# A split-fp32 adaLN/FFN kernel: one load queue in order of use, and F's first part 240 columns wide

## The chip, the cores and the metric

One core of one Trainium2 chip runs the whole program. The metric is the device time of one execution in microseconds; before the change the median of three runs is 77.58 us (77.48 to 77.68).

## The reference, cut to what matters

Eight batches of 128 tokens (1024 tokens) with 512 features. Two layers, each a dense product plus a mixture of eight rank-16 adapters:

```python
# layer 1: W (512x512), Wr (8x512), A (8x16x512), B (8x512x16)
base   = x @ W.T
logits = x @ Wr.T + 5.0 * one_hot(itok)            # per batch
topw, topi = top_k(logits, 2); gates = scatter(softmax(topw), topi)
y = base + 2.0 * einsum('bter,bte,eor->bto', x @ A, gates, B)
# layer 2: W_base (512x512), b_base, W_gate (8x512), W_thr, b_thr, A2, B2
p = softmax(y @ W_gate.T); thr = sigmoid(y @ W_thr.T + b_thr) / 8
w = relu(p - thr); w = w / (sum(w) or 1)
out = x + y @ W_base.T + b_base + 2.0 * einsum('ner,ne,eor->no', y @ A2, w, B2)
```

All tensors are float32.

## The kernel before, in words

**The algebra.** Layer 2 is linear in y apart from its gates, so the kernel never forms `x @ W.T`. It builds a matrix F on the chip. F has, for each of the 512 features of x (K = 4 blocks of 128), 786 columns: 136 of layer 1 (`M1`: A and Wr), 138 "narrow" ones of layer 2 (A2, W_gate, W_thr and a column of padding, carried through W), and 512 "wide" ones (W_base carried through W, plus the identity, for the residual x). The last two groups are `W.T @ M2T`, 650 columns, with the four 128-row blocks q = 0 to 3 of W's outputs as the contraction. The same M2T times B of layer 1 gives G, which carries the first layer's adapters through the second layer.

**Precision.** TensorE multiplies in fp32r. Each operand is split in two, a high part (a cast to fp32r) and a low part (the rest, by a subtraction), and each product is three passes: high by high, high by low, low by high. ScalarE makes the high parts of M2T, x and F, VectorE the high part of W and all low parts of these.

**Parts.** The 650 columns of `W.T @ M2T` don't fit a PSUM bank of 512, so they are two parts (`CUT`, `PART`, lines 58 and 59), 324 and 326 columns wide. Four feature blocks k by two parts fill all eight PSUM banks (`F_BANK`, line 134).

**Order of TensorE** (from line 319). Seven warm-up matmuls on zeros (line 333, wait for a VectorE memset); eight identity passes (`f_identity`, line 341), which put the residual's identity into the banks and wait for `shifted_ident`, which VectorE clears and GpSimd fills; then F (`f_pass`, line 336, helper line 338), for each q eight high-by-high passes (four k by two parts) and 16 passes with a low operand: 96 in all. Then `x_narrow` (line 372) for tiles 0 to 3 (12 passes of 274 columns each), the product G (24 passes, one half per part), `x_narrow` for tiles 4 to 7, and from there the wide products `out_x` with the transposes, gates and adapter products of both layers between them. TensorE's order is written out by hand; semaphores tie it to the others.

**Loads.** Before, SP issues both parts of M2T q=0, then W q and M2T q for q = 1 to 3, then x chunk 0, M1T, x chunks 1 to 3 (two tiles of 128 tokens each) and the rest (lines 182 to 195). ACT's queue issues the two halves of W q=0 (line 239) ahead of the load of the activation table.

**ScalarE** (from line 246) casts the parts of M2T for all q, then the four x chunks with M1T after the first (line 253), and then copies F's parts out of PSUM (`f_part`), between them the `xn` tiles that `x_narrow` made. **VectorE** (from line 520) clears `zeros` and `shifted_ident`, then for q=0 casts both halves of W, subtracts M2T part 0, W whole, M2T part 1; the same for q = 1 to 3 with W whole; then `x_low` and `f_low` (helper `minus`, line 512) and the chains of small operations of the gates.

Of the kernel before, what the change touches and what calls it, by code (L numbers as in the profile page):

```python
# [30 lines left out]
BF16 = mybir.dt.bfloat16  # L31
I32 = mybir.dt.int32

P = 128
# [4 lines left out]
EXP_FINITE = 87.0  # L39
WARM_UP = 7  # L40


def adaln_ffn_kernel(nc, xT, itok, W, M1T, M2T, B1, B2T, b_base, b_thr, out):
    CHUNKS, _, K, CT = xT.shape
# [12 lines left out]
    NF = NX + O  # L57
    CUT = (N2 + O) // 4 * 2
    PART = [(0, CUT), (CUT, N2 + O)]
# [7 lines left out]
    with ctx:  # L67
        def sb(name, shape, dt=F32):
            return ctx.enter_context(nc.sbuf_tensor(name, shape, dt))

        def sem(name):
# [13 lines left out]

        zeros = sb("zeros", [P, P], BF16)
        ident = sb("ident", [P, P])
# [71 lines left out]

        zeros_set, w_hi, w_lo, m2_lo, m1_lo, x_lo, f_lo, g_lo, hg_lo, hw_lo = map(sem, (  # L160
            "zeros_set", "w_hi", "w_lo", "m2_lo", "m1_lo", "x_lo", "f_lo", "g_lo", "hg_lo", "hw_lo"))
        gap_set, hg_set, y2_set, shift_set, hw_set, out_set, step_done = map(sem, (
# [18 lines left out]
        def _(sp):  # L181
            for i, (a, b) in enumerate(PART):
                sp.dma_start(M2T_sb[:, 0, a:b], M2T[:, 0, a:b]).then_inc(ld_m2_part[i], 16)
            for q in range(1, Q):
                sp.dma_start(W_sb[:, q, :], W[:, q, :]).then_inc(ld_w[q - 1], 16)
                sp.dma_start(M2T_sb[:, q, :], M2T[:, q, :]).then_inc(ld_m2[q - 1], 16)
# [50 lines left out]
        def _(act):  # L237
            for h, (a, b) in enumerate(W_HALF):
                act.dma_start(W_sb[:, 0, a:b], W[:, 0, a:b]).then_inc(ld_w_half[h], 16)  # L239
            nc.scalar.preload_act_table(ACT.Exp)  # L240

            def copy(dst, src):

                return nc.scalar.copy(dst, src)  # L244

            for q in range(Q):
                for i, (a, b) in enumerate(PART):
# [4 lines left out]
                    copy(M2T_hi[:, q, a:b], M2T_sb[:, q, a:b]).then_inc(m2_hi, 1)  # L252
            for c in range(CHUNKS):
                act.wait_ge(ld_x[c], 16)
                copy(xT_hi[:, :, chunk_tok(c)], xT_sb[:, :, chunk_tok(c)]).then_inc(x_hi, 1)
                if c == 0:
                    act.wait_ge(ld_m1, 16)
                    copy(F_hi[:, :, 0:N1], M1T_sb[:, :, :]).then_inc(m1_hi, 1)

# [6 lines left out]
            for k in range(K):  # L266
                f_part(0, k)

            def xn_copy(t):

                act.wait_ge(xn_mm, t + 1)
                copy(xn[:, t, :], bank[XN_BANK[t % 2]][:, 0:NX]).then_inc(xn_sc, 1)
# [24 lines left out]
            for t in range(GROUP):  # L297
                f_part(1, t)
                xn_copy(t)
            exp_gap(0)  # L300

# [17 lines left out]
        def _(pe):  # L319
# [10 lines left out]

            pe.wait_ge(zeros_set, 1)
            for _ in range(WARM_UP):
                nc.tensor.matmul(bank[0][:, 0:P], zeros[:, :], zeros[:, :], start=True, stop=True)

# [17 lines left out]

            for q in range(Q):

                for i in range(2):
                    pe.wait_ge(m2_hi, 2 * q + i + 1)
                    for k in range(K):
                        if i == 0 and q == 0 and k * P in (a for a, _ in W_HALF):
                            pe.wait_ge(w_hi, 1 + k * P * 2 // D)
                        elif i == 0 and k == 0:  # L360
                            pe.wait_ge(w_hi, q + 2)
                        f_pass(q, k, i, W_hi, M2T_hi)
                pe.wait_ge(w_lo, q + 1)
                for i in range(2):
                    pe.wait_ge(m2_lo, 2 * q + i + 1)
                    for k in range(K):
                        f_pass(q, k, i, W_hi, M2T_lo)
                        mm = f_pass(q, k, i, W_lo, M2T_hi, last=q == Q - 1)
                        if q == Q - 1:
                            mm.then_inc(f_mm, 1)  # L370
# [130 lines left out]
        def _(dve):  # L501
# [17 lines left out]

            nc.vector.memset(zeros[:, :], 0.0).then_inc(zeros_set, 1)  # L520
            nc.vector.memset(shifted_ident[:, :], 0.0).then_inc(shifted_zero, 1)
            for q in range(Q):
                if q == 0:
                    for h, (a, b) in enumerate(W_HALF):
                        dve.wait_ge(ld_w_half[h], 16)
                        nc.vector.tensor_copy(W_hi[:, 0, a:b], W_sb[:, 0, a:b]).then_inc(w_hi, 1)  # L526
                else:
                    dve.wait_ge(ld_w[q - 1], 16)
                    nc.vector.tensor_copy(W_hi[:, q, :], W_sb[:, q, :]).then_inc(w_hi, 1)
                for i, (a, b) in enumerate(PART):  # L530
                    dve.wait_ge(m2_hi, 2 * q + i + 1)
                    minus(M2T_lo[:, q, a:b], M2T_sb[:, q, a:b], M2T_hi[:, q, a:b]).then_inc(m2_lo, 1)
                    if i == 0:
                        dve.wait_ge(w_hi, q + 2)
                        minus(W_lo[:, q, :], W_sb[:, q, :], W_hi[:, q, :]).then_inc(w_lo, 1)

# [192 lines left out]
```

## Time and profile before

| | |
|---|---|
| median of three runs | 77.58 us (77.48 to 77.68) |
| the profiled execution's own time | 77.65 us |
| its span, first to last instruction | 75.9 us |
| TensorE busy | 71.1 us, 94% of the span, 425 matmuls |
| VectorE busy | 42.7 us, 56% |
| ScalarE busy | 20.0 us, 26% |
| GpSimd busy | 6.0 us, 8% |
| DMA | 7.70 MB, mean 102 GB/s |

Times in the rows are microseconds from the start of the span. PE is TensorE's matmul, PEld its weight load, DVE VectorE, ACT ScalarE, POOL GpSimd, SP SyncE; a q behind a name is the engine's sequencer, where DMAs are issued. Matmuls overlap in the pipeline: a row's busy time contains one matmul's latency, so the spacing between starts, not the duration, tells what a pass costs in a row of passes. A busy TensorE is therefore not evidence of a full rate, and the idle time ahead of it is what a load or a cast can be blamed for.

### The profile page before, as it was taken

How to read it: one execution, taken by the hardware profiler on the slowest of the kernel's cores; microseconds unless marked ns; L12 is line 12 of the kernel's file. 1: busy time of each engine (PE TensorE's matmuls, PEld its weight loads, DVE VectorE, ACT ScalarE, POOL GpSimd, SP SyncE). 2: the span in 40 equal slices, each digit the busy share in tenths (PEclk: the TensorE clock that was granted, in tenths of full speed). 3: DMA queues.
4: the chain of work that ended last, by engine and by line, in shares of the span. 5: the costliest groups of instructions: out<-in, count | busy, mean ns of one | idle time of the engine just before them, and what ended most of it. 6: DMA issues, size and time to landing. Idle time of an engine off the chain costs nothing.

```text
span 75.9 us, 1148 instructions
## 1 busy us (share of the span) xinstructions
PE 71.1 (94%) x425; PEld 63.4 (84%) x425; DVE 42.7 (56%) x122; ACT 20.0 (26%) x43; POOL 6.0 (8%) x13
## 2 busy tenths in 40 slices
PE   4958999999999999999999999999999999999960
PEld 3518999999999999999888889888888878998850
DVE  2029889870899868900689838919726030303460
ACT  1541356677833414222710060030011000000000
POOL 2400000002993000000000000000000000000000
PEclk9999999999999999999999999999999999999999
DMA  0899999998000000000000000000022302030364
GB/s 6 217 286 289 394 389 365 348 349 285 6 0 0 0 0 0 4 0 9 0 0 0 0 0 0 0 0 0 0 76 71 138 28 110 0 138 0 138 247 167
DMA packets 5716, 7.70 MB, mean 102 GB/s; under 512 B 720, under 2 KB 3536, under 8 KB 5712
## 3 DMA queue, kind: packets, MB, share of 16 engines
q1 hardware_dynamic: 5424, 7.38, 29.1%
q10 hardware_dynamic: 288, 0.26, 1.1%
q8 instruction: 3, 0.05, 0.3%
q14 instruction: 1, 0.01, 0.0%
HBM read 5.55 MB, written 2.10 MB: 101 GB/s over the span
## 4 chain that ended last, share of the span: by engine, by line
PE 89%; DMA 6%; DVE 1%; ACTq 1%; issue 0%
PE bank L323 65%; PE bank L338 19%; DMA W_sb<-in_W_dram 6%; PE bank L423 2%; PE bank L393 2%; DVE xT_sb L677 1%; ACTq L239 1%; DVE W_hi L526 0%
## 5 line engine op out<-in xcount | busy, mean ns | idle before, releaser
L323 PE MATMUL bank<-F_hi,xT_hi 128*128 128x274 f32 (+2 forms) x68 | 23.1, 339 | 0.0
L323 PE MATMUL bank<-F_hi,xT_lo 128*128 128x274 f32 (+2 forms) x68 | 22.6, 332 | 0.0
L323 PE MATMUL bank<-F_lo,xT_hi 128*128 128x274 f32 (+2 forms) x68 | 22.6, 332 | 0.0
L323 PEld LDWEIGHTS bank<-F_hi,xT_lo 128*128 128x128 f32 x68 | 12.8, 189 | 1.2
L323 PEld LDWEIGHTS bank<-F_lo,xT_hi 128*128 128x128 f32 x68 | 12.9, 189 | 1.0
L323 PEld LDWEIGHTS bank<-F_hi,xT_hi 128*128 128x128 f32 x68 | 12.8, 189 | 1.0
L651 DVE TENSOR_TENSOR xT_sb<-bank,b_sb 128x512 f32<-128x512 f32 x7 | 4.8, 690 | 10.9 <-PE bank L323 10.9
L338 PE MATMUL bank<-M2T_lo,W_hi 128*128 128x324 f32 (+1 forms) x32 | 9.7, 314 | 0.0
L338 PE MATMUL bank<-M2T_hi,W_lo 128*128 128x324 f32 (+1 forms) x32 | 9.6, 312 | 0.0
L338 PE MATMUL bank<-M2T_hi,W_hi 128*128 128x324 f32 (+1 forms) x32 | 5.8, 317 | 1.1 <-DVE W_hi L526 1.1
L338 PEld LDWEIGHTS bank<-M2T_hi,W_hi 128*128 128x128 f32 x32 | 4.9, 188 | 1.9 <-ACT M2T_hi L244 1.0
L512 DVE TENSOR_TENSOR xT_lo<-xT_sb,xT_hi 128x1024 fp32r<-128x1024 f32 x4 | 6.0, 1531 | 0.7 <-ACT xT_hi L244 0.7
L338 PEld LDWEIGHTS bank<-M2T_lo,W_hi 128*128 128x128 f32 x32 | 6.0, 188 | 0.1
L338 PEld LDWEIGHTS bank<-M2T_hi,W_lo 128*128 128x128 f32 x32 | 6.0, 188 | 0.0
L244 ACT COPY xn<-bank 128x274 f32<-128x274 f32 x8 | 3.1, 389 | 8.3 <-PE bank L323 8.3
L244 ACT CAST M2T_hi<-M2T_sb 128x324 fp32r<-128x324 f32 (+1 forms) x8 | 3.4, 463 | 5.6 <-DMA M2T_sb<-in_M2T_dram 5.6
L244 ACT CAST xT_hi<-xT_sb 128x1024 fp32r<-128x1024 f32 x4 | 4.2, 1050 | 2.1 <-DMA xT_sb<-in_xT_dram 2.1
L512 DVE TENSOR_TENSOR F_lo<-bank,F_hi 128x324 fp32r<-128x324 f32 (+1 forms) x8 | 3.5, 488 | 2.1 <-ACT F_hi L244 2.1
L512 DVE TENSOR_TENSOR M2T_lo<-M2T_sb,M2T_hi 128x324 fp32r<-128x324 f32 (+1 forms) x8 | 4.0, 494 | 0.6 <-ACT M2T_hi L244 0.6
L244 ACT CAST hwT_hi<-bank 128x512 fp32r<-128x512 f32 x2 | 1.2, 586 | 11.0 <-PE bank L393 11.0
L323 PE MATMUL bank<-G_lo,hgT_hi 128*128 128x512 f32 (+1 forms) x9 | 3.3, 369 | 0.0
L323 PE MATMUL bank<-G_hi,hgT_hi 128*128 128x512 f32 (+1 forms) x9 | 3.3, 368 | 0.0
(95 smaller groups left out, 91.6 us busy)
## 6 DMA issues: line engine op xcount, KB each, us to landing
xT_sb<-in_xT_dram SPq DMA_DIRECT2D x4, 512.0 KB, 8.9
out_dram<-xT_sb SPq DMA_DIRECT2D x7, 256.0 KB, 2.0
M2T_sb<-in_M2T_dram SPq DMA_DIRECT2D x3, 325.0 KB, 6.5
W_sb<-in_W_dram SPq DMA_DIRECT2D x3, 256.0 KB, 6.1
M1T_sb<-in_M1T_dram SPq DMA_DIRECT2D x1, 272.0 KB, 7.7
W_sb<-in_W_dram ACTq DMA_DIRECT2D x2, 128.0 KB, 4.0
B_sb<-in_B_dram SPq DMA_DIRECT2D x1, 256.0 KB, 8.6
B2T_sb<-in_B2T_dram SPq DMA_DIRECT2D x1, 256.0 KB, 6.6
```

The costliest lines, as they stand in the source:

```text
L239: act.dma_start(W_sb[:, 0, a:b], W[:, 0, a:b]).then_inc(ld_w_half[h], 16)
L244: return nc.scalar.copy(dst, src)
L323: mm = nc.tensor.matmul(dst, lhsT, rhs, start=first and n == 0, stop=last and n == len(terms) - 1)
L338: return nc.tensor.matmul(bank[F_BANK[i][k]][:, 0:b - a], W_part[:, q, k * P:(k + 1) * P], M2T_part[:, q, a:b], start=False, stop=last)
L393: last = nc.tensor.transpose(bank[TR_BANK[g]][:, i * P:(i + 1) * P], h[:, g * GROUP + i, :], ident[:, :])
L423: last = nc.tensor.matmul(bank[Y2_BANK[j % 2]][:, i * N2:(i + 1) * N2], hgT[:, tok(PAIR * j + i)], G_narrow[:, :], start=True, stop=True)
L512: return nc.vector.tensor_tensor(lo, whole, hi.bitcast(F32), ALU.subtract)
L651: nc.vector.tensor_tensor(out_sb[:, t, :], bank[OUT_BANK[t % RING]][:, :], b_sb[:, :], ALU.add).then_inc(out_set, 1)
L677: nc.vector.tensor_tensor(out_sb[:, T - 1, half], bank[HALF_BANK[h]][:, 0:HALF], b_sb[:, half], ALU.add).then_inc(out_set, 1)
```

## The change

It does five things. (1) Both halves of W q=0 are issued by SP, between the first and the second part of M2T q=0; ACT's queue issues nothing. (2) `CUT` becomes 240, so that the parts are 240 and 410 columns wide; both G's halves and `shifted_ident` follow (`WIDE` is 410). (3) For q=0 TensorE goes through part 0 by halves of W: for the first two k high by high, high by low, low by high, then the same for the last two; then part 1. VectorE follows that order and subtracts W q=0 in halves. q = 1 to 3 stay as they were, but for the count of `w_lo` and the place of VectorE's waits. (4) The warm-up has ten matmuls instead of seven, and reads the constant one, which the program's preamble has in SBUF, in place of a tile that VectorE clears. (5) ScalarE's cast of x chunk 2 moves behind the copies of F's part 0, and that of chunk 3 behind the xn copy of tile 1.

```diff
--- before.py
+++ after.py
@@ -37,7 +37,8 @@
 MAX_THRESHOLD = 0.125
 MASKED = -3.0e38
 EXP_FINITE = 87.0
-WARM_UP = 7
+WARM_UP = 10
+NARROW_PART = 240
 
 
 def adaln_ffn_kernel(nc, xT, itok, W, M1T, M2T, B1, B2T, b_base, b_thr, out):
@@ -55,7 +56,7 @@
     PAIR = 2
     NX = N1 + N2
     NF = NX + O
-    CUT = (N2 + O) // 4 * 2
+    CUT = max(NARROW_PART, N2)
     PART = [(0, CUT), (CUT, N2 + O)]
     W_HALF = [(0, D // 2), (D // 2, D)]
     WIDE = max(b - a for a, b in PART)
@@ -83,7 +84,6 @@
         itok_sb = sb("itok_sb", [P, T], I32)
 
 
-        zeros = sb("zeros", [P, P], BF16)
         ident = sb("ident", [P, P])
         shifted_ident = sb("shifted_ident", [P, 2 * WIDE + P], BF16)
         xT_hi = sb("xT_hi", [P, K, T * P], F32R)
@@ -157,8 +157,8 @@
         m2_hi, m1_hi, x_hi, f_hi, xn_sc, gn_sc, g_hi, hg_sc, hg_hi, hw_hi, exp1, exp2 = map(sem, (
             "m2_hi", "m1_hi", "x_hi", "f_hi", "xn_sc", "gn_sc", "g_hi", "hg_sc", "hg_hi", "hw_hi", "exp1", "exp2"))
 
-        zeros_set, w_hi, w_lo, m2_lo, m1_lo, x_lo, f_lo, g_lo, hg_lo, hw_lo = map(sem, (
-            "zeros_set", "w_hi", "w_lo", "m2_lo", "m1_lo", "x_lo", "f_lo", "g_lo", "hg_lo", "hw_lo"))
+        w_hi, w_lo, m2_lo, m1_lo, x_lo, f_lo, g_lo, hg_lo, hw_lo = map(sem, (
+            "w_hi", "w_lo", "m2_lo", "m1_lo", "x_lo", "f_lo", "g_lo", "hg_lo", "hw_lo"))
         gap_set, hg_set, y2_set, shift_set, hw_set, out_set, step_done = map(sem, (
             "gap_set", "hg_set", "y2_set", "shift_set", "hw_set", "out_set", "step_done"))
 
@@ -179,8 +179,14 @@
 
         @block.sync
         def _(sp):
-            for i, (a, b) in enumerate(PART):
+            def load_m2_part(i):
+                a, b = PART[i]
                 sp.dma_start(M2T_sb[:, 0, a:b], M2T[:, 0, a:b]).then_inc(ld_m2_part[i], 16)
+
+            load_m2_part(0)
+            for h, (a, b) in enumerate(W_HALF):
+                sp.dma_start(W_sb[:, 0, a:b], W[:, 0, a:b]).then_inc(ld_w_half[h], 16)
+            load_m2_part(1)
             for q in range(1, Q):
                 sp.dma_start(W_sb[:, q, :], W[:, q, :]).then_inc(ld_w[q - 1], 16)
                 sp.dma_start(M2T_sb[:, q, :], M2T[:, q, :]).then_inc(ld_m2[q - 1], 16)
@@ -235,8 +241,6 @@
 
         @block.scalar
         def _(act):
-            for h, (a, b) in enumerate(W_HALF):
-                act.dma_start(W_sb[:, 0, a:b], W[:, 0, a:b]).then_inc(ld_w_half[h], 16)
             nc.scalar.preload_act_table(ACT.Exp)
 
             def copy(dst, src):
@@ -250,12 +254,14 @@
                     elif i == 0:
                         act.wait_ge(ld_m2[q - 1], 16)
                     copy(M2T_hi[:, q, a:b], M2T_sb[:, q, a:b]).then_inc(m2_hi, 1)
-            for c in range(CHUNKS):
+            def x_high(c):
                 act.wait_ge(ld_x[c], 16)
                 copy(xT_hi[:, :, chunk_tok(c)], xT_sb[:, :, chunk_tok(c)]).then_inc(x_hi, 1)
-                if c == 0:
-                    act.wait_ge(ld_m1, 16)
-                    copy(F_hi[:, :, 0:N1], M1T_sb[:, :, :]).then_inc(m1_hi, 1)
+
+            x_high(0)
+            act.wait_ge(ld_m1, 16)
+            copy(F_hi[:, :, 0:N1], M1T_sb[:, :, :]).then_inc(m1_hi, 1)
+            x_high(1)
 
             def f_part(i, k):
 
@@ -265,6 +271,7 @@
 
             for k in range(K):
                 f_part(0, k)
+            x_high(2)
 
             def xn_copy(t):
 
@@ -297,6 +304,8 @@
             for t in range(GROUP):
                 f_part(1, t)
                 xn_copy(t)
+                if t == 1:
+                    x_high(3)
             exp_gap(0)
 
             act.wait_ge(g_mm, 1)
@@ -328,9 +337,9 @@
 
 
 
-            pe.wait_ge(zeros_set, 1)
+            ones = nc.const_aps.tensor(1.0, [P, P], BF16)
             for _ in range(WARM_UP):
-                nc.tensor.matmul(bank[0][:, 0:P], zeros[:, :], zeros[:, :], start=True, stop=True)
+                nc.tensor.matmul(bank[0][:, 0:P], ones, ones, start=True, stop=True)
 
 
             def f_pass(q, k, i, W_part, M2T_part, last=False):
@@ -350,17 +359,34 @@
                 for k in range(K):
                     f_identity(k, i)
 
-            for q in range(Q):
-
+            for h in range(2):
+                ks = range(h * K // 2, (h + 1) * K // 2)
+                pe.wait_ge(m2_hi, 1)
+                pe.wait_ge(w_hi, h + 1)
+                for k in ks:
+                    f_pass(0, k, 0, W_hi, M2T_hi)
+                pe.wait_ge(m2_lo, 1)
+                for k in ks:
+                    f_pass(0, k, 0, W_hi, M2T_lo)
+                pe.wait_ge(w_lo, h + 1)
+                for k in ks:
+                    f_pass(0, k, 0, W_lo, M2T_hi)
+            pe.wait_ge(m2_hi, 2)
+            for k in range(K):
+                f_pass(0, k, 1, W_hi, M2T_hi)
+                f_pass(0, k, 1, W_lo, M2T_hi)
+            pe.wait_ge(m2_lo, 2)
+            for k in range(K):
+                f_pass(0, k, 1, W_hi, M2T_lo)
+
+            for q in range(1, Q):
+
+                pe.wait_ge(w_hi, q + 2)
                 for i in range(2):
                     pe.wait_ge(m2_hi, 2 * q + i + 1)
                     for k in range(K):
-                        if i == 0 and q == 0 and k * P in (a for a, _ in W_HALF):
-                            pe.wait_ge(w_hi, 1 + k * P * 2 // D)
-                        elif i == 0 and k == 0:
-                            pe.wait_ge(w_hi, q + 2)
                         f_pass(q, k, i, W_hi, M2T_hi)
-                pe.wait_ge(w_lo, q + 1)
+                pe.wait_ge(w_lo, q + 2)
                 for i in range(2):
                     pe.wait_ge(m2_lo, 2 * q + i + 1)
                     for k in range(K):
@@ -517,22 +543,27 @@
             def over_rank(v):
                 return v.unsqueeze(3).broadcast_to([P, v.shape[1], E, R])
 
-            nc.vector.memset(zeros[:, :], 0.0).then_inc(zeros_set, 1)
             nc.vector.memset(shifted_ident[:, :], 0.0).then_inc(shifted_zero, 1)
-            for q in range(Q):
-                if q == 0:
-                    for h, (a, b) in enumerate(W_HALF):
-                        dve.wait_ge(ld_w_half[h], 16)
-                        nc.vector.tensor_copy(W_hi[:, 0, a:b], W_sb[:, 0, a:b]).then_inc(w_hi, 1)
-                else:
-                    dve.wait_ge(ld_w[q - 1], 16)
-                    nc.vector.tensor_copy(W_hi[:, q, :], W_sb[:, q, :]).then_inc(w_hi, 1)
-                for i, (a, b) in enumerate(PART):
-                    dve.wait_ge(m2_hi, 2 * q + i + 1)
-                    minus(M2T_lo[:, q, a:b], M2T_sb[:, q, a:b], M2T_hi[:, q, a:b]).then_inc(m2_lo, 1)
-                    if i == 0:
-                        dve.wait_ge(w_hi, q + 2)
-                        minus(W_lo[:, q, :], W_sb[:, q, :], W_hi[:, q, :]).then_inc(w_lo, 1)
+            def m2_low(q, i):
+                a, b = PART[i]
+                dve.wait_ge(m2_hi, 2 * q + i + 1)
+                minus(M2T_lo[:, q, a:b], M2T_sb[:, q, a:b], M2T_hi[:, q, a:b]).then_inc(m2_lo, 1)
+
+            for h, (a, b) in enumerate(W_HALF):
+                dve.wait_ge(ld_w_half[h], 16)
+                nc.vector.tensor_copy(W_hi[:, 0, a:b], W_sb[:, 0, a:b]).then_inc(w_hi, 1)
+                if h == 0:
+                    m2_low(0, 0)
+                dve.wait_ge(w_hi, h + 1)
+                minus(W_lo[:, 0, a:b], W_sb[:, 0, a:b], W_hi[:, 0, a:b]).then_inc(w_lo, 1)
+            m2_low(0, 1)
+            for q in range(1, Q):
+                dve.wait_ge(ld_w[q - 1], 16)
+                nc.vector.tensor_copy(W_hi[:, q, :], W_sb[:, q, :]).then_inc(w_hi, 1)
+                m2_low(q, 0)
+                dve.wait_ge(w_hi, q + 2)
+                minus(W_lo[:, q, :], W_sb[:, q, :], W_hi[:, q, :]).then_inc(w_lo, 1)
+                m2_low(q, 1)
 
             def x_low(c):
                 dve.wait_ge(x_hi, c + 1)
```

## Rows read from the trace of the kernel before

**Rows 1.** The chain that ended last, shares of the span by engine.

```profile
PE 89%; DMA 6%; DVE 1%; ACTq 1%; issue 0%
```

**Rows 2.** The same chain in order of time: start us, length us, engine, tile, line.

```profile
1.15 4.41 DMA W_sb<-in_W_dram
...
5.93 14.41 PE bank L338 x94
...
36.16 0.44 PE bank L393 x4
36.60 2.79 PE bank L323 x12
39.39 0.94 PE bank L423 x8
```

**Rows 3.** TensorE's waits: total us, times, longest.

```profile
PE bank L338 <- DVE W_hi L526: 1.1, 2, 0.7
```

**Rows 4.** Timeline of TensorE: start us, busy us, line, operation, [idle before].

```profile
1.00 0.93 PE L333 MATMUL bank<-zeros 128*128 128x128 bf16 x7 [1.00 <-DVE zeros L520]
1.95 2.35 PE L345 MATMUL bank<-shifted_ident 128*128 128x324 bf16 x8
4.70 0.53 PE L338 MATMUL bank<-M2T_hi,W_hi 128*128 128x324 f32 x2 [0.41 <-DVE W_hi L526]
...
12.99 1.36 PE L338 MATMUL bank<-M2T_hi,W_hi 128*128 128x324 f32 x8
...
16.59 1.37 PE L338 MATMUL bank<-M2T_hi,W_hi 128*128 128x324 f32 x8
```

**Rows 5.** Timeline of ScalarE and VectorE, 4 to 8 us.

```profile
4.26 0.30 DVE L526 CAST W_hi<-W_sb 128x256 fp32r<-128x256 f32 x1 [2.90 <-DMA W_sb<-in_W_dram]
...
5.38 0.46 ACT L244 CAST M2T_hi<-M2T_sb 128x326 fp32r<-128x326 f32 x1 [0.85 <-DMA M2T_sb<-in_M2T_dram]
...
5.59 0.29 DVE L526 CAST W_hi<-W_sb 128x256 fp32r<-128x256 f32 x1 [1.03 <-DMA W_sb<-in_W_dram]
5.80 0.49 DVE L512 TENSOR_TENSOR M2T_lo<-M2T_sb,M2T_hi 128x324 fp32r<-128x324 f32 x1
...
6.20 0.68 DVE L512 TENSOR_TENSOR W_lo<-W_sb,W_hi 128x512 fp32r<-128x512 f32 x1
...
7.44 0.83 ACT L244 CAST M2T_hi<-M2T_sb 128x324 fp32r<-128x324 f32 x2 [1.60 <-DMA M2T_sb<-in_M2T_dram]
```

**Rows 6.** DMA issues: start, us on the sequencer; last, line 185 from issue to landing.

```profile
0.74 0.89 ACTq L239 DMA_DIRECT2D W_sb<-in_W_dram  x2
0.74 0.88 SPq L183 DMA_DIRECT2D M2T_sb<-in_M2T_dram  x2
...
DMA to landing us min/median/max: 4.9/6.1/6.7
```

**Rows 7.** Timeline of TensorE's last 12 passes, first and last.

```profile
71.66 0.28 PE L323 MATMUL bank<-G_hi,hgT_hi 128*128 128x256 f32 x1
...
72.97 0.28 PE L323 MATMUL bank<-B2T_hi,hwT_lo 128*128 128x256 f32 x1
```

**Rows 8.** Windows: span, busy by engine, PEclk, DMA share, GB/s (last).

```profile
4.40:4.80 0.40, 0.10 (x1) 0.13 (x2) 0.16 (x1) 0.12 (x1) 0.00 (x0) 1.00 0.96 320
...
5.60:6.00 0.40, 0.07 (x1) 0.07 (x1) 0.40 (x2) 0.24 (x1) 0.00 (x0) 1.00 0.85 250
```

**Rows 9.** Groups of the page: busy us, mean ns of one, idle before.

```profile
L244 ACT CAST xT_hi<-xT_sb 128x1024 fp32r<-128x1024 f32 x4 | 4.2, 1050 | 2.1 <-DMA xT_sb<-in_xT_dram 2.1
```

**Rows 10.** Timeline of VectorE at the start.

```profile
0.97 0.38 DVE L521 MEMSET shifted_ident<- 128x390 uint32 x1
```

**Rows 11.** Timeline of VectorE, 24 to 33 us.

```profile
24.34 1.88 DVE L512 TENSOR_TENSOR F_lo<-bank,F_hi 128x326 fp32r<-128x326 f32 x4
...
27.00 0.19 DVE L566 SCALAR_TENSOR_TENSOR logit<-spoken,xn 128x32 f32<-128x32 f32 x1 [0.65 <-ACT xn L244]
...
31.66 0.75 DVE L512 TENSOR_TENSOR G_lo<-bank,G_hi 128x186 fp32r<-128x186 f32 x2
```

## The prediction

> **What bounds the kernel now.** I read the chain of work that ended last first. TensorE holds 89% of the span, DMA 6% [rows 1]. In order of time the chain is short: a W transfer for 4.41 us from 1.15, one VectorE cast, and from 5.93 us matmuls without a break until one VectorE add and the last store [rows 2]. So every place after 5.93 us is TensorE's own length, and what a change can win lies ahead of 5.93 or in the number and spacing of passes. The waits of TensorE say the same: in the work itself it waits only for `W_hi`, 1.1 us in two waits [rows 3]. In its timeline two passes of F go at 4.70, then nothing until 5.93, then 94 passes in a row; the first pass of q=2 is at 12.99 and of q=3 at 16.59, so 24 passes (one q) take 3.60 us, 0.150 each [rows 2, 4]. The 94 passes of 14.41 us are 0.153 each in the mean, 0.149 once the start is over. Counted back from 12.99 by 24 of 0.149, q=1 began at 9.41, and the first part of x_narrow follows q=3 at 16.59 + 3.60 = 20.19.
>
> Why 5.93: W's second half landed just before its cast at 5.59. Four loads shared the time until then. W's first half was cast at 4.26, M2T's second part at 5.38, W's second half at 5.59 [rows 5], each within 0.02 us of its landing; M2T's first part (162 KB) was there before 4.26. The loads of this stretch are 581 KB in all (2 x 128 of W, 325 of M2T).
>
> **Spacing of passes, for both shapes.** The last 12 passes have 256 columns and start from 71.66 to 72.97, 11 steps of 0.119 us [rows 7]; 324 columns take 0.149 (above); 12 of 512 take 2.79, 0.2325 each [rows 2]. From 324 either way the slope is 0.44 ns a column, so a straight line gives 0.112 for 240 and 0.187 for 410. Before, a pair of parts costs 2 x 0.149 = 0.298; after, 0.112 + 0.187 = 0.299. There are 48 such pairs in F and 12 in the product with B1: no change in TensorE's work. The bounds for 240 columns, which no row shows: below, 0.110, the spacing of the 128-column transposes (4 in 0.44) [rows 2], above, 0.119, the spacing of the 256-column rows; 60 x (-0.002 to +0.007) is -0.1 to +0.4 us. I take the line, since 240 is next to 256. A much dearer case is a rival below.
>
> **The loads.** Removed: two issues on ACT's queue. Added: the same two on SP's, between M2T's parts. Each issue takes SP about 0.44 us, and what was issued behind them (W q=1, M2T q=1 and on to the x chunks) is issued 0.9 us later [rows 6]. That costs nothing as long as the queue is still full: the W loads of q=1 to 3 needed 4.9 to 6.7 us from issue to landing, far more than 0.9. M2T q=1 was cast at 7.44 [rows 5], and I keep 7.42 as its landing, because the bytes ahead of it are the same. Issue times in the new order: M2T part 0 at 0.74, W halves at about 1.18 and 1.62, M2T part 1 at 2.06.
>
> Now the bytes in the order of use: 120, 248, 376 and 581 KB summed. Before, 290 KB had landed at 4.24 and all 581 by 5.57, 219 KB per us. Along that line W half 0 lands at 4.24 - 42/219 = 4.05, half 1 at 4.63, M2T part 1 at 5.57 at the latest; M2T part 0 is at about 3.5. But some of W q=1 moved in that time too: the window from 4.4 to 4.8 shows 320 GB/s with both queues at work, which would bring the 291 KB left at 4.24 home by 4.24 + 0.91 = 5.15; with SP's queue alone, 5.6 to 6.0, it is 250 [rows 8], which gives 4.24 + 1.16 = 5.40. I take 5.40, nearest to a queue that works alone, and keep 5.15 and 5.57 as ends. The Trainium skill, "DMA: Bandwidth & Descriptors", section "Issuing engines are not separate DMA queues", says that DMAs of several issuers run on the same 16 engines and that issuing from more than one saves only issue time; by that rule the rate stays at the two-queue value, M2T part 1 lands at 5.15, and the result would be only some 0.05 us better than mine, because the other path of the next paragraph then decides.
>
> **From landing to the end of q=0.** Durations by size: ScalarE's cast takes 0.46 us for 324 columns and 1.05 for 1024, so 0.39 for 240 and 0.53 for 410; VectorE's subtraction 0.49 for 324 and 0.68 for 512, so 0.41, 0.58, and 0.42 for 256; W's half cast 0.30; TensorE starts 0.04 to 0.05 after what it waits for [rows 5, 9]. VectorE starts its next operation before the last one ends: 0.21 behind a half cast (5.59 to 5.80), and 0.40 behind a subtraction of 324 columns (5.80 to 6.20) [rows 5]; I use 0.32 and 0.34 for 240 and 256 columns.
> Path by part 0: `W_hi` half 0 starts at 4.07 and ends 4.36, TensorE's two high passes begin at 4.40. M2T_lo starts at 4.28, W_lo half 0 at 4.60 and ends 5.02. `W_hi` half 1 starts at 4.94, ends 5.24. W_lo half 1 starts then and ends 5.68. TensorE's last two passes of part 0 begin at 5.73 and end by 5.96.
> Path by part 1: landing 5.40, cast from 5.42 to 5.96, first pass at 6.01. M2T_lo of part 1 is done by 6.6, ahead of its use after 8 passes (7.5).
> So the two paths meet at 6.0, and 12 passes of 0.187 follow, 2.24: q=0 ends at 8.25. Its other half needs nothing of q=1, whose high cast for 240 columns is ready at 7.44 + 0.39 = 7.83, with TensorE's start 7.88. Before, q=1 started at 9.41. Gain 9.41 - 8.25 = **1.16 us**. The cover of q=1's loads is then 0.37 us; if it goes, each 0.1 us of later landing costs 0.1. It also caps the gain: 9.41 - 7.88 = 1.53. q=2 and q=3 begin at 11.8 and 15.4, 1.2 earlier than before; TensorE had no wait for their inputs [rows 3], and by the landings (4.9 to 6.7 after issues that end near 4) they were there before 12: covered.
>
> **Warm-up.** Removed: one memset and its wait. TensorE starts at about 0.85 instead of 1.00; ten passes at (0.93 - 0.31)/6 = 0.103 end near 1.9. The identity passes wait for the larger `shifted_ident` (948 instead of 780 columns, so 0.46 instead of 0.38 us, but it starts at 0.83 instead of 0.97) and POOL's select after it: within 0.1 us of 1.95. Eight of them, the same columns, take until 4.1 to 4.3, before the first F pass at 4.40 [rows 4, 10]. I cost all this at nothing; if the identities were 0.3 late, TensorE would still have the wait up to 6.0.
>
> **Later x copies.** ScalarE and VectorE now do chunk 2 behind part 0 of F and chunk 3 behind xn of tile 1. F's first part finishes at 17 to 18 us; chunk 2 is then split by about 20.4, used near 28.6. The copy of chunk 3 follows xn of tile 1 (x_narrow begins at 19.0, 24 passes of 0.127 end at 22.1) and ends near 23.6, its subtraction at 24.8, and the four subtractions of F part 1 (four in 1.88 for 326 columns, so 2.3) queued behind it at about 27.0. They ended at 26.2 before. Behind them on VectorE is the gate chain of group 0, which began at 27.00 and let G_lo end at 32.4; the transposes need it at 36.16 before and 35.0 after [rows 2, 11]. Some 2.5 us of cover remain, so nothing on the path. The chains after that start from the last xn copy and move with TensorE.
>
> **Sum.** Against the profiled execution, 77.65 us (span 75.9 and 1.75 around it): 77.65 - 1.16 = 76.49. The median of the three runs is 77.58, 0.07 lower, so 76.4. I call less than 0.3% (0.23 us) no change, about what a measurement of this kernel can tell.
>
> **Rivals.**
> (a) The single queue starts W late: W half 0 lands as much later as its issue moved, 4.24 + 0.44 = 4.68. Speaking for it: its issue really moves, and W half 0 landed 3.5 us after an issue at 0.74, most of it not its 128 KB. Against: the bytes ahead of it shrink by 42 KB. Then part 0 ends at 6.59, q=0 at 8.83, gain 0.6: 77.0 us [rows 5, 6]. Chance 0.13.
> (b) TensorE's slow level lasts longer. The granted clock reads 1.00 in both windows shown [rows 8], but the eight identity passes lie (2.35 - 0.47)/7 = 0.27 apart for 324 columns, the 1.2 GHz level, and the pair at 4.70, through in 0.53, is at the 2.4 GHz one [rows 4]. TensorE was busy from 1.00 to 4.30 before that. It will be as busy after. If all of q=0 ran at the slow level, it would need 12 x 0.20 + 12 x 0.342 = 6.5 us from 4.4, end at 10.9, and the kernel would take 79.1; half of it, some 77.7. The Trainium skill, "TensorE: Matmul & The Clock Gate", section "What's actually happening", says that the window of the activity monitor runs free of the kernel's start, so the switch can fall elsewhere in any run; the three times before, within 0.2 us, speak against a large effect here. Chance 0.07.
> (c) The other side: passes under 256 columns run like plain f32. All F and B1 passes before have 256 columns or more, so no row excludes it. The plain f32 product of 138 columns is two records of 0.94/8 = 0.1175 us each [rows 2], 1.7 ns a column; at that rate 240 columns cost 0.40, 0.29 more, times 60 is +17 us: about 94 us. It turns the sign from 0.02 us extra per 240-column pass (60 x 0.02 = 1.2). Against it: the 256-column rows, 16 columns away, lie on the line with no sign of a step. Chance 0.08.
> (d) q=1's inputs land over 1 us later, since its issues moved and smaller pieces go first; the stall moves from q=0 to q=1 and nothing is left: 77.5. Against: same bytes ahead, queue never empty. Chance 0.06.
>
> **How the numbers follow.** My forecast has 0.66, with its own range 76.0 to 76.9 (cap 1.53, the ends 5.15 and 5.57, the spacing bound +0.4). (a) is 0.13 and faster too. (b) splits over all three, (d) is mostly no change. Faster 0.79, same 0.08, slower 0.13. The range 75.9 to 77.3 takes in (a) and leaves out most of (b) and (d) and all of (c).
>
> **What would show it.** TensorE's first F passes at 4.3 to 4.5, the first 410-column pass near 6.0, the first pass of q=1 near 8.2 and x_narrow starting 1.2 earlier than 20.2, then no idle time to the end; 240-column passes 0.112 apart; M2T q=1 cast still near 7.44; no wait of TensorE on chunk 2 or 3. I am wrong if W half 0 lands after 4.5, if M2T q=1 lands after 8, or if the 240-column passes lie more than 0.12 apart.

## The result, and the profile after

The changed kernel takes 77.02 us in the median of ten runs (76.65 to 77.33). Against the kernel before in the same rounds the ratio is 0.991 (95% interval 0.988 to 0.994), 0.7 us faster. The forecast was 76.4, a gain of 1.16 us. Executions more than 1.5% above the fastest of their kernel in the same rounds are left out of all ratios: of the kernel before these are over half (60 of 98, 78.5 to 79.7 us), of the changed kernel none of sixteen (ten, and six of a repeat), so that over all ten and ten executions the medians are 78.85 and 77.02.

The profiled execution took 76.65 us (span 74.8), 1.00 less than that of before. Its chain, start and length, then the line:

```profile
0.74 0.39 SPq L184
...
3.08 4.74 DMA M2T_sb<-in_M2T_dram
...
7.84 0.40 ACT M2T_hi L248
8.24 0.14 issue
8.38 11.00 PE bank L347 x72
19.38 15.84 PE bank L332 x120
35.21 0.44 PE bank L419 x4
```

Before, the chain hung on a W load of q=0 and was TensorE from 5.93 us [rows 2]. Now it goes through SP's issues and the load of M2T q=1, whose cast starts at 7.84, and TensorE's unbroken stretch begins with q=1. Where 120 passes of x_narrow and G took 15.82 us, they take 15.84, and the transposes stand 0.95 us earlier than at 36.16. The timeline of TensorE:

```profile
0.78 1.22 PE L342 MATMUL bank<-const-bfloat16-1.0 128*128 128x128 bf16 x10 [0.78 <-PEq L749]
1.96 2.32 PE L354 MATMUL bank<-shifted_ident 128*128 128x240 bf16 x8
4.07 0.48 PE L347 MATMUL bank<-M2T_hi,W_hi 128*128 128x240 f32 x2
...
5.73 0.41 PE L347 MATMUL bank<-M2T_hi,W_hi 128*128 128x410 f32 x1
...
7.29 0.91 PE L347 MATMUL bank<-M2T_lo,W_hi 128*128 128x410 f32 x4
8.38 1.44 PE L347 MATMUL bank<-M2T_hi,W_hi 128*128 128x240 f32 x8 [0.18 <-ACT M2T_hi L248]
...
12.06 1.35 PE L347 MATMUL bank<-M2T_hi,W_hi 128*128 128x240 f32 x8
...
15.61 1.36 PE L347 MATMUL bank<-M2T_hi,W_hi 128*128 128x240 f32 x8
```

q=1 starts at 8.38 where it was 9.41 [rows 4]; q=0 would have been over at 8.04 (7.29 and four passes of 0.187), so 0.34 us are a wait for M2T. The row shows 0.18 of them as idle, since a matmul's latency counts as busy. q=1 takes 3.68 us (8.38 to 12.06) and q=2 3.55 (12.06 to 15.61). What fed it, in the timelines of ScalarE and then VectorE:

```profile
2.85 0.39 ACT L248 CAST M2T_hi<-M2T_sb 128x240 fp32r<-128x240 f32 x1 [0.82 <-DMA M2T_sb<-in_M2T_dram]
5.09 0.54 ACT L248 CAST M2T_hi<-M2T_sb 128x410 fp32r<-128x410 f32 x1 [1.85 <-DMA M2T_sb<-in_M2T_dram]
7.84 0.83 ACT L248 CAST M2T_hi<-M2T_sb 128x240 fp32r<-128x240 f32 x2 [2.21 <-DMA M2T_sb<-in_M2T_dram]
```

```profile
3.62 0.29 DVE L554 CAST W_hi<-W_sb 128x256 fp32r<-128x256 f32 x1 [2.26 <-DMA W_sb<-in_W_dram]
...
4.55 0.30 DVE L554 CAST W_hi<-W_sb 128x256 fp32r<-128x256 f32 x1
```

The loads of q=0 landed up to 0.45 us earlier than forecast (W half 0 at 3.60, M2T part 1 at 5.07), that of q=1 0.40 later (7.82 for 7.42). The windows show a lower rate. From the first line on: before; the changed kernel; the changed kernel with W q=0 on ACT's queue (e1 below). Last columns: DMA share and GB/s.

```profile
2.80:6.00 3.20, 2.09 (x9) 0.90 (x7) 0.71 (x3) 1.07 (x3) 0.17 (x1) 1.00 0.96 291
```

```profile
2.80:6.00 3.20, 3.20 (x19) 2.27 (x18) 1.98 (x6) 0.93 (x2) 0.17 (x1) 1.00 0.82 221
```

```profile
2.80:6.00 3.20, 2.75 (x11) 1.66 (x10) 1.42 (x5) 1.07 (x3) 0.18 (x1) 1.00 0.98 292
```

One queue moved 70 GB/s less, with the DMA engines idle for a sixth of the time. Part of it can be the issues: a load is issued every 0.47 us (0.39 to 0.44 and a gap), and 128 KB (131,072 bytes) each 0.47 us are no more than 280 GB/s, a bound for the three small loads. It can't be all: by 3.51 us SP had issued every load up to M2T q=1, 1162 KB or 1.19 MB, of which 0.92 MB had moved by 6.0 (0.70 to 2.80 at 102 GB/s, then 221), and the engines were still not full. The next stretch, before and then the changed kernel:

```profile
6.00:7.60 1.60, 1.60 (x10) 1.48 (x11) 1.60 (x4) 0.16 (x1) 0.00 (x0) 1.00 0.97 292
```

```profile
6.00:7.60 1.60, 1.60 (x10) 1.60 (x9) 0.68 (x2) 0.00 (x0) 0.00 (x0) 1.00 0.81 262
```

No run shows what left the engines idle there. In the repeat (e0) this stretch had a share of 0.98, and the one ahead of it 0.86.

### The profile page after: what moved, and what is told of

Same layout as the page of the kernel before. It is cut to its first block, busy times and chain, and to the rows that moved or that the text cites. A ratio compares the mean times of both kernels' runs of the same rounds, so it can differ in the third digit from the quotient of the medians.

```text
span 74.8 us, 1154 instructions
## 1 busy us (share of the span) xinstructions
PE 71.2 (95%) x428; PEld 63.9 (85%) x428; DVE 42.2 (56%) x122; ACT 19.7 (26%) x43; POOL 6.1 (8%) x13
## 4 chain that ended last, share of the span: by engine, by line
PE 85%; DMA 6%; SPq 3%; issue 1%; DVE 1%; ACT 1%
PE bank L332 66%; PE bank L347 15%; DMA M2T_sb<-in_M2T_dram 6%; PE bank L449 3%; PE bank L419 2%; SPq L188 1%; SPq L184 1%; SPq L191 1%; DVE xT_sb L708 1%; ACT M2T_hi L248 1%
## 5 line engine op out<-in xcount | busy, mean ns | idle before, releaser
L347 PE MATMUL bank<-M2T_hi,W_lo 128*128 128x240 f32 (+1 forms) x32 | 9.3, 314 | 0.0
L347 PE MATMUL bank<-M2T_lo,W_hi 128*128 128x240 f32 (+1 forms) x32 | 8.6, 312 | 0.0
L538 DVE TENSOR_TENSOR xT_lo<-xT_sb,xT_hi 128x1024 fp32r<-128x1024 f32 x4 | 5.3, 1320 | 4.0 <-ACT xT_hi L248 4.0
L347 PE MATMUL bank<-M2T_hi,W_hi 128*128 128x240 f32 (+1 forms) x32 | 6.6, 321 | 0.2 <-ACT M2T_hi L248 0.2
L248 ACT CAST M2T_hi<-M2T_sb 128x240 fp32r<-128x240 f32 (+1 forms) x8 | 3.4, 463 | 7.5 <-DMA M2T_sb<-in_M2T_dram 7.5
L538 DVE TENSOR_TENSOR M2T_lo<-M2T_sb,M2T_hi 128x240 fp32r<-128x240 f32 (+1 forms) x8 | 3.9, 493 | 2.0 <-ACT M2T_hi L248 2.0
L538 DVE TENSOR_TENSOR F_lo<-bank,F_hi 128x240 fp32r<-128x240 f32 (+1 forms) x8 | 3.4, 484 | 0.0
L248 ACT CAST F_hi<-bank 128x240 fp32r<-128x240 f32 (+1 forms) x8 | 3.2, 446 | 0.4 <-PE bank L347 0.4
```

The source lines that it names most:

```text
L347: return nc.tensor.matmul(bank[F_BANK[i][k]][:, 0:b - a], W_part[:, q, k * P:(k + 1) * P], M2T_part[:, q, a:b], start=False, stop=last)
L538: return nc.vector.tensor_tensor(lo, whole, hi.bitcast(F32), ALU.subtract)
```

## Experiments

**e0: the changed kernel again.**

> The changed kernel again, unedited, on the same chip and in the same rounds as the next ones. 76.65 to 77.3, median 77.0. Theory 'the landing of M2T q=1 moves from execution to execution': the first pass of q=1 lies at another place than 8.38 if the profiled time is another than 76.65, by as much. Rival 'the switch of the clock moves': q=1 begins at the same place behind its cast, or q=0's passes show the wide spacing longer.

76.69 us in the median (76.55 to 76.96), ratio 0.9905 (0.9867 to 0.9942). Its profile (76.57) has q=1 at 8.28, M2T q=1 cast at 7.74, no wait ahead of it: the cast came 0.1 earlier and q=0 ended 0.1 later, and the time moved with q=1's start. Neither theory alone.

**e1: two queues.** Edit: the loop over `W_HALF` moved from SP back ahead of ACT's table load.

> The changed kernel with both halves of W q=0 issued by ACT's queue again. In the changed kernel's profile q=1 began at 8.38 instead of the forecast 8.25, because M2T q=1 landed at 7.82 and not at 7.42. Theory 'one queue moves less': M2T q=1 lands near 7.4 again, q=1 begins near 8.0 to 8.2 and the kernel is 0.2 to 0.4 us faster than the changed one (76.3 against 76.65 profiled), unless W half 0, now shared, lands over 0.4 later than 3.60. Rival 'order of use is what brings the gain': W half 1 lands near 5.3 to 5.6 as before, q=0 ends at 8.4 or later and the kernel is the same or up to 0.3 us slower than the changed one.

77.38 us median, ratio 0.994 (0.990 to 0.998), where e2 and e3, in the same rounds on one queue, have 0.989: on the side of the rival, though the intervals overlap. M2T q=1 was cast at 7.30, as the theory said (VectorE's subtraction of its part began at 7.72, for 8.26 in the changed kernel), but W half 0 came at 4.31 instead of 3.62 and W half 1 at 5.54 instead of 4.55. The order was worth at least what the rate was. The other parts of the change, with the loads on two queues, still gain 0.5 us on the kernel before.

The profiled execution is one of three near 79 us (78.93; 3 of 14). Its passes of 410 columns show why: up to 9.50 they lie 0.34 apart, the 1.2 GHz level, and the next two steps are 0.30 and, from 9.80 on, 0.20 us.

```profile
9.16 0.55 PE L347 MATMUL bank<-M2T_hi,W_lo 128*128 128x410 f32 x1
9.50 0.47 PE L347 MATMUL bank<-M2T_hi,W_hi 128*128 128x410 f32 x1
9.80 0.35 PE L347 MATMUL bank<-M2T_hi,W_lo 128*128 128x410 f32 x1
```

TensorE had been idle for 0.45 us ahead of its first F pass (4.75). The granted clock reads 1.00 in these windows too (6.0 to 8.0 and 8.0 to 9.6), so the level can be read from the spacing only.

**e2: even parts.** Edit: `CUT = (N2 + O) // 4 * 2`.

> The changed kernel with parts of 324 and 326 columns, all else as changed. Theory 'the cap is the landing of M2T q=1': M2T part 0 (162 KB) and W half 0 land about 0.15 later, q=0 still ends by 8.4, before or with the input of q=1, so the time is within 0.15 us of the changed kernel's. Rival 'the narrow part is needed': q=0 ends 0.3 us or more later and the kernel loses that.

76.83 us, ratio 0.989 (0.983 to 0.995), like the changed kernel. TensorE was through with q=0 earlier and waited longer for M2T q=1:

```profile
7.19 0.76 PE L347 MATMUL bank<-M2T_lo,W_hi 128*128 128x326 f32 x4
8.39 0.83 PE L347 MATMUL bank<-M2T_hi,W_hi 128*128 128x324 f32 x4 [0.44 <-ACT M2T_hi L248]
```

So the 240 columns brought nothing that these runs can tell.

**e3: the old warm-up.** Edit: `WARM_UP = 7`, the memset of `zeros` and its wait back.

> The changed kernel with seven warm-up matmuls on a cleared tile, as before, and the memset ahead of the other. Theory 'loads': same time as the changed kernel within 0.1 us. Rival 'clock': without the longer warm-up some executions keep the 1.2 GHz level longer, as some executions of the kernel before, which took 78.8 to 79.5 us instead of 77.5 to 77.9, seem to; then this one too shows executions near 78 to 79 us, and a median over 0.3 us above the changed kernel's.

76.87 us (76.66 to 77.44), ratio 0.989 (0.983 to 0.996): no difference. In its profile the first F passes still ran at 1.2 GHz spacing, and the time was the same 76.66, because the slack of 0.34 us ahead of q=1 took it up.

**e4: the kernel before with the new warm-up.** Edit: ten matmuls on the constant one in it.

> The kernel before with the new warm-up alone (ten matmuls on the constant one). Theory 'loads': the same best time as before, 77.5 us, and as many executions near 79 as before. Rival 'clock': the best time stays, but the executions near 79 us become rarer or vanish, and the median falls by about 1 us.

Ratio 0.996 (0.991 to 1.000); the median of all 13 executions was 77.54 against 78.61 of the kernel before, with 3 of 13 above 78.6 us against 12 of 23. That leans to the rival, on few executions. The profiled one took 78.89 us, and shows what a long one is made of:

```profile
1.87 2.35 PE L344 MATMUL bank<-shifted_ident 128*128 128x324 bf16 x8
4.74 3.00 PE L337 MATMUL bank<-M2T_hi,W_hi 128*128 128x324 f32 x8 [0.52 <-DVE W_hi L524]
7.54 0.47 PE L337 MATMUL bank<-M2T_lo,W_hi 128*128 128x324 f32 x1
7.80 0.47 PE L337 MATMUL bank<-M2T_hi,W_lo 128*128 128x324 f32 x1
...
9.14 0.31 PE L337 MATMUL bank<-M2T_lo,W_hi 128*128 128x324 f32 x1
9.29 0.31 PE L337 MATMUL bank<-M2T_hi,W_lo 128*128 128x324 f32 x1
```

Passes of 324 columns are 0.26 to 0.27 us apart until 9.1, the 1.2 GHz level, and 0.15 from there, the 2.4 GHz level. TensorE had been idle for 0.5 us ahead of 4.74. q=1 began at 10.64 instead of 9.41, and the end is 1.24 us later than that of the execution before. It is what rival (b) described, in the kernel before and in e1 and e10; no profile of the changed kernel shows it.

**e5: the kernel before with one queue.** Edit: the loads of W q=0 issued by SP between M2T's parts, ACT's two removed.

> The kernel before with its first four loads on SP's queue in the order of use, nothing else. Theory 'order of the loads brings most of the gain': W half 0 is cast near 3.6 instead of 4.26 and W half 1 near 4.6 instead of 5.59; TensorE starts the saturated stretch near 5.1 to 5.4 instead of 5.93, M2T q=1 lands near 7.8, and the kernel gains 0.5 to 0.9 us on the one before. Rival 'the halves of W and the narrow part bring it': TensorE's third group waits for W_lo as a whole (VectorE's 0.68 us behind M2T_lo), and the gain is below 0.3 us.

78.53 us, ratio 1.006 (1.001 to 1.012): slower by 0.5 us, which neither theory had. q=1 did begin earlier, at 8.76. But all later loads came later, x chunk 3 at 18.99 for 17.78, and ScalarE's queue has its cast ahead of F's copies. TensorE's waits, then the chain:

```profile
PE bank L327 <- DVE F_lo L516: 1.3, 1, 1.3
```

```profile
19.01 1.05 ACT xT_hi L248
20.05 0.34 ACT F_hi L248
20.39 0.02 issue
20.42 0.51 DVE F_lo L516
20.92 0.14 issue
21.06 16.03 PE bank L327 x120
```

x_narrow stood ready at 19.63 and began at 21.06.

**e6: q=0 in the old order.** Edit: TensorE's eight high passes over both parts first, then the 16 low ones; the rest as changed.

> The changed kernel with TensorE's order of q=0 as before (eight high passes over both parts, then the low ones), VectorE's order and all loads as changed. Theory 'the landing of M2T q=1 caps it': the high passes of part 1 wait for its cast (5.63), 12 part-0 passes can't go ahead of it, q=0 ends 0.2 to 0.5 later than 8.04, at 8.2 to 8.5, so at most 0.2 us is lost. Rival 'the halves are needed': 0.5 us or more is lost.

Four executions, 77.16 to 77.31 and one of 79.25 (median 77.25, profiled 77.19); ratio 0.989 with an interval of 0.977 to 1.001, too wide to tell from the changed kernel. In the profile q=1 began at 9.00, 0.6 behind the changed kernel's. The high passes of part 1 wait until 5.67 for their cast, with part 0's low passes queued behind them. A loss of 0.2 to 0.6 us, not settled closer.

**e7: x casts back to the front.** Edit: `x_high(2)` and `x_high(3)` directly behind `x_high(1)`.

> The changed kernel with all four x casts ahead of F's copies again, as before. The prediction had this move at nothing. Theory 'one queue lands x chunk 3 near 18.7 instead of 17.8, and with the casts ahead of F's copies TensorE waits for F_lo': x_narrow begins 1.0 to 1.4 us later than at 19.2, with a wait of TensorE on F_lo, and the kernel takes 77.7 to 78.1. Rival 'the move hides nothing': within 0.2 us of the changed kernel.

78.22 us, ratio 1.011 (1.007 to 1.016): 1.5 us slower than the changed kernel (e0, same rounds), as its theory had it, and slower than the kernel before. The same wait as in e5:

```profile
PE bank L330 <- DVE F_lo L536: 1.0, 1, 1.0
```

Its first 8 us have the program of the changed kernel, and they came out otherwise:

```profile
5.01 0.63 PE L345 MATMUL bank<-M2T_hi,W_lo 128*128 128x240 f32 x2
5.43 0.63 PE L345 MATMUL bank<-M2T_hi,W_hi 128*128 128x240 f32 x2
...
8.64 1.37 PE L345 MATMUL bank<-M2T_hi,W_hi 128*128 128x240 f32 x8
```

Pairs of passes took 0.43 us until about 6, the 1.2 GHz level. M2T q=1 was cast at 7.79, but q=1 began at 8.64, with no wait ahead of it, 0.26 behind the changed kernel's profile.

**e8, e9: W q=1 on ACT's queue.** Edit: `act.dma_start(W_sb[:, 1, :], ...)` behind the table load, SP's removed; e9 with even parts as well.

> The changed kernel with the load of W q=1 issued by ACT's queue behind the table load (about 2.1 us) instead of by SP at 2.61, all else as changed. Theory 'SP's issues, one per 0.47 us, feed the loads too slowly': M2T q=1 is issued at 2.6 instead of 3.08 and lands near 7.4 to 7.5 instead of 7.82, the first pass of q=1 is near 8.05 instead of 8.38, 0.3 us faster than the changed kernel, 76.3. Rival 'the engines move no more': it lands at 7.8 again, or the loads of q=0 are pushed back as much, and nothing is gained.

> The same with parts of 324 and 326 columns. With M2T q=1 no longer late, theory 'the cap hid what the even parts cost or gave': q=0 ended near 7.8 with even parts and 8.04 with 240 and 410, so this one can be 0.1 to 0.3 us faster than the one with 240 columns, less 0.08 for the longer cast. Rival: the same within 0.1 us.

Both are misses. Ratio 0.993 (0.986 to 1.000) for e8, profiled 77.37, but 7 of its 12 executions took 78.8 to 79.3 us; of e9, profiled 77.52, 4 of 6 took 78.9 to 79.0, and there is no ratio. The issue didn't wait for the table load: it ran at 0.77, beside it. So 256 KB that are needed only for q=1 went with the first, and W half 0 was cast at 4.86 (5.14 in e9). ScalarE's timeline, then TensorE's:

```profile
0.74 1.28 ACT L245 ACT_TABLE_LOAD   x1 [0.74 <-PEq L751]
0.77 0.38 ACTq L246 DMA_DIRECT2D W_sb<-in_W_dram  x1
```

```profile
5.30 0.46 PE L349 MATMUL bank<-M2T_hi,W_hi 128*128 128x240 f32 x2 [1.00 <-DVE W_hi L556]
```

**e10: the same issue behind ACT's first cast.** Edit: it stands behind `copy(M2T_hi[:, 0, 0:CUT], ...)`.

> The changed kernel with the load of W q=1 issued by ACT's queue behind its first cast (near 3.0), so that it does not run ahead of the loads of q=0 as it did when it was issued at 0.77. Theory 'a second queue adds only what SP's issues cost': W half 0 stays at 3.6, M2T q=1 is issued at 2.6 and lands near 7.4; q=1 begins at 8.05 and the kernel takes 76.3. Rival 'the engines are the limit, not the issues': it lands at 7.6 to 7.8, and the gain is under 0.15 us.

Ratio 0.994 (0.990 to 0.998), median 77.07: 0.4 us worse than e0 in the same rounds. The profile is of one of its two long executions (78.85 of 13), again with TensorE idle ahead of F (0.47 us) and the 1.2 GHz spacing until 9.5. M2T q=1 was cast at 6.45, far ahead, but W half 0 came at 4.33 and the W load of q=1 itself at 7.96. In both places that were tried the second queue took its share from the loads of q=0.

**e11: M2T q=1 in two loads.** Edit: a load of 120 and one of 205 KB, a wait of ScalarE ahead of each cast.

> The changed kernel with the load of M2T q=1 in its two parts, 120 and 205 KB, so that the first high passes of q=1 wait for less. Theory 'bytes in order': part 0 lands 0.5 to 0.8 us ahead of 7.82, its cast is done before q=0 ends at 8.04, q=1 begins at 8.05, and the kernel is 0.3 us faster than the changed one, 76.3, with less spread. Rival 'one more issue, one more delay': all later loads land 0.4 later and q=2 or x_narrow waits instead; nothing gained.

76.81 us (76.69 to 77.34), ratio 0.993 (0.990 to 0.997), e0 76.69: nothing gained. Part 0 of q=1 was cast at 6.75, a full microsecond earlier, and yet q=1 began at 8.57:

```profile
4.07 0.75 PE L354 MATMUL bank<-M2T_hi,W_hi 128*128 128x240 f32 x2
4.62 0.63 PE L354 MATMUL bank<-M2T_lo,W_hi 128*128 128x240 f32 x2
5.04 0.63 PE L354 MATMUL bank<-M2T_hi,W_lo 128*128 128x240 f32 x2
5.47 0.58 PE L354 MATMUL bank<-M2T_hi,W_hi 128*128 128x240 f32 x2
5.88 0.39 PE L354 MATMUL bank<-M2T_lo,W_hi 128*128 128x240 f32 x2
...
8.57 1.37 PE L354 MATMUL bank<-M2T_hi,W_hi 128*128 128x240 f32 x8
```

Until 5.8 a pair of passes takes 0.43 us, at 1.2 GHz, and 0.22 from there. In the profile of the changed kernel the pairs were at 2.4 GHz from 4.39 on.

**e12: the kernel before with 26 warm-up matmuls**, on the constant one.

> The kernel before with 26 warm-up matmuls on the constant one, so that TensorE is busy from 0.78 without a gap until its eight high passes can run at 5.8. Theory 'the switch to 2.4 GHz comes at a time that differs from execution to execution, and an idle gap ahead of F (4.3 to 4.7, 5.2 to 5.9 in the kernel before) can put it off to 9 us or later': the executions above 78.5 us, over half of those of the kernel before, vanish; all lie between 77.6 and 78.3 us (two high passes that used to run early now come 0.3 later). Rival 'the slow executions have another cause': the same share above 78.5.

Eleven of twelve executions took 77.42 to 78.56, the kernel before beside them 77.35 to 79.71 with 14 of 23 above 78.56; the ratio is 1.003 (0.998 to 1.008). That is what the theory asked for, though the place of the switch in these eleven wasn't seen, and the run can't tell the closed gap from the longer work ahead of F. The twelfth, 78.93, is the profiled one, and there F ran at 2.4 GHz: x chunk 3 landed at 19.34, and TensorE waited 1.3 us for F_lo. So there is a second cause, the one of e5, and it can meet the old order of casts without any change to the loads. How the long executions of the kernel before divide between the two isn't known: none of them was profiled.

**e13: one queue and the later x casts, nothing else of the change.**

> The kernel before with the loads of q=0 on one queue and x chunks 2 and 3 cast later, no more: parts of 324 and 326 columns, q=0 in the old order, the old warm-up. One queue alone took q=1's start from 9.41 to 8.76 but lost 0.9 us in all, since x_narrow then waited 1.3 us for F_lo behind the cast of chunk 3. Theory 'these two belong together': the wait is gone, x_narrow begins near 19.5, the kernel takes 77.0 to 77.3, leaving 0.2 to 0.4 us for halves and cut. Rival 'another cover is missing': a new wait of TensorE behind 8 us, and more than 77.5.

77.07 us, ratio 0.992 (0.988 to 0.996), eight of twelve within 76.96 to 77.16; the others took 77.44, 77.70, 79.77 and 79.92, the last two at a mean granted clock of 0.978, and have no profile. The wait is gone. With the casts in the old place the one queue lost 0.5 us (e5), with the later ones it gains 0.6: that is nearly the whole gain. It isn't the only way to one, since e1 gains 0.5 us on two queues. The later casts alone, and the halves of W alone, were not run.

**e14: the changed kernel without warm-up.**

> The changed kernel without warm-up matmuls, so TensorE starts with the identities at 1.96. Theory 'the switch follows TensorE's first work': F's passes of q=0 run at the 1.2 GHz level longer, q=0 ends 0.3 to 1.2 us later depending on the execution, 77.0 to 78.0 us. Rival 'M2T q=1 is the limit': up to 0.15 us lost, as at the old warm-up of seven.

Three executions near 76.9, three from 78.9 to 79.4. The profiled one (76.92) had 1.2 GHz spacing until 5.5, but what it waited for was a load: M2T part 1 of q=0 landed at 5.78, and the first 410-column pass began at 6.39. Seven matmuls did as well as ten (e3); without any, half of six executions were long.

## Why the prediction was right or wrong

**Where the kernel is bound, and the work.** Right. Passes of 240 columns lie 0.113 us apart (forecast 0.112), of 410 columns 0.187 (0.187), and the three q behind the first take 10.83 us where they took 10.75 (9.43 to 20.18, then 8.38 to 19.21). Rival (c), the step below 256 columns, is dead:

```profile
9.66 0.27 PE L347 MATMUL bank<-M2T_lo,W_hi 128*128 128x240 f32 x1
9.77 0.28 PE L347 MATMUL bank<-M2T_hi,W_lo 128*128 128x240 f32 x1
```

**The loads of q=0.** Right in order, too cautious in size: 3.60 for 4.05 and 5.07 for 5.40. That moved the first 410-column pass from 6.01 to 5.73, and alone would have given a gain of 1.37 us. Rival (a) fell: W half 0 was issued later and landed earlier.

**"That costs nothing as long as the queue is still full."** This is the step that failed. The queue was not full: share 0.82, 221 GB/s for 291 in the window above. I had seen 4.9 us from issue to landing and taken it for a queue that never runs dry. M2T q=1 landed 0.40 us late and took 0.34 of the 1.37, so that q=1 began at 8.38 for a forecast 8.25. Rival (d) had this mechanism at over 1 us. The Trainium skill, "DMA: Bandwidth & Descriptors", section "Issuing engines are not separate DMA queues", says that a second issuer saves only issue time. The traces agree that the DMA engines are shared (e1, e8, e10: what one queue gained, the other lost). That the issue time was all that one queue lacked they don't show: the engines were idle in part with over 200 KB issued and not yet moved.

**"It will be as busy after."** This is the step that I hold for the rest of the miss, in the warm-up's term of nothing and the 0.07 of rival (b), and it is shown only in part. The switch to 2.4 GHz came by 4.4 in the profile of the changed kernel, at about 5.0 in e3, 5.8 in e11 and 6 in e7. Where it came late it cost: q=1 began at 8.57 in e11 and 8.64 in e7, with its input cast before, for 8.28 and 8.38 in the two profiles of the changed kernel. The kernel before had TensorE idle in more than half of 4.7 to 5.9 [rows 4], so a switch by 5.9 cost it little; the changed one runs eight to twelve passes there, and a 240-column pass costs 0.1 us more at 1.2 GHz. I had given this little, on three times that lay together by chance.

That the ten executions gained 0.7 us and not the 1.0 of the profiled one fits this, but isn't shown. The profiled 76.65 is the lowest time of the ten, by chance. As an estimate, from the pairs of 8.28 and 76.57, 8.38 and 76.65, 8.57 and 76.80, the median of 77.02 would need q=1 to begin at 8.8 to 8.9, and no profile of the changed kernel shows one so late. The Trainium skill, "TensorE: Matmul & The Clock Gate", section "What's actually happening", has the monitor's window run free of the kernel's start, which agrees with places that differ between executions of the same opening (4.4 and about 6).

**Later x casts at nothing.** Right for the whole change: G_lo ended at 33.0 (forecast some 32.5), against 35.21 for the transposes, 2.2 us of cover. But I never asked what the old place would cost with the loads 0.9 us later: 1.5 us (e7). The move is the cover of the queue's change, not an edit beside it, so that the forecast came out well here partly by luck.

What stays open: why one queue left the DMA engines idle in part; the share of TensorE's order by halves of W (0.2 to 0.6 us, e6); and how the missing 0.4 to 0.5 us of the ten executions splits between the two failed steps, since single profiles can't give a mean place of the switch.

## What to carry to other kernels

Order early loads by use on one queue, but don't take it for full: read the DMA share of the stretch, and count the issues, since bytes per issue over the time of an issue is the most that it can feed (here 280 GB/s for loads of 128 KB). When loads move, look along every in-order engine for a copy of late data that stands ahead of an urgent one. And work that is pulled into TensorE's first microseconds must be priced at the clock that it will find there, from more than one execution.

## What the hardware showed that was not expected

A DMA issued on ScalarE's queue behind the load of an activation table didn't wait for it: issue at 0.77, table load from 0.74 to 2.02 us (e8). And the clock's switch differed by up to 5 us between executions of nearly the same start: 4.4 in one profile, about 9.1 in another (e4) and 9.5 in two more (e1, e10). In these three, and in none of the kernels on one queue with a warm-up, TensorE was idle for 0.45 to 0.52 us ahead of its first F pass. Long executions, near 79 us, are frequent in the kernels with such a gap (60 of 98 of the kernel before, 3 of 14 in e1, 7 of 12 in e8 with a gap of 1.0 us), and there is none in the 42 of the changed kernel, e2, e3, e7 and e11, which have no gap. It is not a rule: e6 and e13 have no gap either and had one of 4 and two of 12, e14 has no gap and no warm-up and had 3 of 6, and the profiles of e8 and of the kernel before show the gap and an early switch.
